# AdaLN attention and mixture-of-experts block: shared gate folded into the down weights on POOL, normalisations as two-tensor operations, and a new order of calls

**Profile.** How to read it: one execution, slowest core, us unless ns; L and a number is a source line. 1 busy time by engine, 2 the same in 40 slices (tenths; PEclk the granted TensorE clock), 3 DMA queues, 4 the chain that set the end, 5 groups by cost and what they waited for, 6 DMA issues and landing times.

```text
span 108.7 us, 2700 instructions
## 1 busy us (share of the span) xinstructions
PE 97.6 (90%) x721; PEld 89.9 (83%) x721; DVE 78.9 (73%) x353; ACT 60.8 (56%) x175; POOL 63.3 (58%) x104
## 2 busy tenths in 40 slices
PE   5999897899999999999899898999999999999500
PEld 5789796799999999999787886989899999999300
DVE  1399999999997777789889799663566566666700
ACT  0434776576649277765525855663777667763100
POOL 7937979496227354672385075356346676666750
PEclk9999999999999999999999999999999999999995
DMA  2895769999970312312032388068899401110000
GB/s 56 214 317 168 207 252 282 363 327 368 395 329 3 145 59 95 145 73 79 0 145 112 91 260 314 31 174 242 244 356 333 168 30 36 31 48 25 27 1 0
DMA packets 12022, 17.78 MB, mean 164 GB/s; under 512 B 1545, under 2 KB 10268, under 8 KB 11752
## 3 DMA queue, kind: packets, MB, share of 16 engines
q1 hardware_dynamic: 9880, 13.20, 37.6%
q0 software_dynamic: 1760, 4.21, 10.6%
q10 hardware_dynamic: 368, 0.20, 1.0%
HBM read 10.77 MB, written 6.25 MB: 157 GB/s over the span
## 4 chain that ended last, share of the span: by engine, by line
PE 63%; POOL 12%; DVE 11%; issue 4%; SPq 3%; DMA 2%; POOLq 1%; ACT 1%; DVEq 0%
PE bank L1560 15%; PE bank L1586 9%; PE bank L1531 7%; PE bank L1510 7%; PE bank L1518 6%; POOL wvog L361 3%; SPq L283 3%; PE bank L1474 3%; PE bank L1546 2%; POOL rstd L349 2%; DMA win<-table 2%; PE bank L1422 2%; PE bank L1435 2%; PE bank L1417 2%; PE bank L1448 2%
## 5 line engine op out<-in xcount | busy, mean ns | idle before, releaser
L1560 PE MATMUL bank<-xt,w_now 128*128 128x128 f32 x184 | 24.7, 277 | 0.2 <-ACT xt L602 0.2
L392 POOL DMA_INDIRECT table<-pay,pos x16 | 16.0, 1002 | 13.3 <-DVE pos L946 9.6
L409 POOL DMA_INDIRECT out<-yg,number x18 | 17.6, 978 | 10.4 <-issue 7.1
L1560 PEld LDWEIGHTS bank<-xt,w_now 128*128 128x128 f32 x184 | 22.3, 191 | 0.3 <-issue 0.3
L1061 DVE TENSOR_TENSOR acte<-bank,sge 128x256 f32<-128x256 f32 x22 | 9.3, 424 | 11.8 <-PE bank L1586 9.1
L1586 PE MATMUL bank<-wdn,acte 128*128 x92 | 14.7, 282 | 0.5 <-DVE again L1051 0.4
L609 ACT ACTIVATE sge<-bank 128x256 f32<-128x256 f32 x22 | 8.5, 384 | 11.7 <-PE bank L1560 11.7
L593 ACT COPY w_now<-wgu 128x512 f32 x23 | 13.8, 613 | 1.0 <-issue 1.0
L1586 PEld LDWEIGHTS bank<-wdn,acte 128*128 128x128 f32 x92 | 12.2, 191 | 1.4 <-issue 1.0
L388 POOL TENSOR_TENSOR rstd<-ve,mhalf 128x2 f32<-128x2 f32 x8 | 5.9, 732 | 7.6 <-DVE ve L894 7.6
L1531 PE MATMUL bank<-wdn,acts 128*128 128x128 f32 x64 | 8.8, 281 | 0.9 <-DVE acts L954 0.5
(11 more groups left out here) (176 smaller groups left out, 230.8 us busy)
## 6 DMA issues: line engine op xcount, KB each, us to landing
win<-table SPq DMA_DIRECT2D x23, 192.5 KB, 4.0
wgu<-w_gu SPq DMA_DIRECT2D x1, 2048.0 KB, 14.2
table<-fill SPq DMA_DIRECT2D x1, 1540.0 KB, 9.8
pay<-gb_all SPq DMA_DIRECT2D x2, 512.0 KB, 4.3
wdn<-w_down SPq DMA_DIRECT2D x1, 1024.0 KB, 15.0
x_all<-x SPq DMA_DIRECT2D x3, 256.0 KB, 5.1
gb_all<-gate_rows SPq DMA_DIRECT2D x1, 512.0 KB, 3.9
gabo<-gate_rows SPq DMA_DIRECT2D x1, 512.0 KB, 4.7
```

What stands on the lines that cost most here:

```text
L392: nc.gpsimd.indirect_dma_start(table, bass.IndirectOffsetOnAxis(pos[:, t:t + 1], 0), pay[:, t, lo:hi], None, element_offset=lo).then_inc(s ...
L409: nc.gpsimd.indirect_dma_start(out_rows, bass.IndirectOffsetOnAxis(at, 0), yg[:, v, :], None, bounds_check=NT * P - 1, oob_is_err=False).t ...
L1560: done = nc.tensor.matmul(to[:, n * P:(n + 1) * P], w_now[k][:, n * P:(n + 1) * P], xt[:, k * P:(k + 1) * P], start=True, stop=True)
```

**Old kernel.**

| | before |
|---|---|
| median of 3 runs | 110.44 us (110.24 to 110.72) |
| the profiled execution | 110.39 us, span 108.7 us |
| PE busy | 97.6 us (90%) |
| DVE busy | 78.9 us (73%) |
| POOL busy | 63.3 us (58%) |
| ACT busy | 60.8 us (56%) |
| chain that ended last | PE 63%, POOL 12%, DVE 11%, issue 4%, SP queue 3% |

**Computes.**

```python
# x: 8 x 256 x 128; 8 experts, F = 256; all float32
mod = (_silu(L0_c) @ L0_wmod).reshape(8, 6, 1, -1)
sa, ca, ga, sb, cb, gb = (mod[:, k] for k in range(6))
ga = (2 * (ga >= 0) - 1) * jnp.maximum(jnp.abs(ga), 0.25)
gb = (2 * (gb >= 0) - 1) * jnp.maximum(jnp.abs(gb), 0.25)
h = _layernorm(x) * (1 + ca) + sa
x = x + ga * attention(h)          # decayed linear attention with a sigmoid gate, + bo
h = _layernorm(x) * (1 + cb) + sb
shared_out = (silu(h @ shared_gate.T) * (h @ shared_up.T)) @ shared_down.T
logits = h @ gate_w.T
top_id, score = argmax(logits), sigmoid(max(logits))
# each row goes through the one expert top_id, on h * score
x = x + gb * (shared_out + routed_out)
```

**Change tried.** The gate gb of a batch is multiplied into a copy of the shared down weights (128 x 256, double buffered) on POOL, so that `down` gives gb * shared_out, and `base_of` adds x1 to it straight out of PSUM; `gated` is gone. The two normalisations and the two additions of EPS on DVE are written as `scalar_tensor_tensor` with two tensor operands. The orders of calls on POOL, ACT, DVE and PE are new; PE loses three `rest(2)` and one `busy(1)`. Orders are shown for the places where the most moves.

```diff
-        shg = [sb(f"shg{s}", [P, L]) for s in range(2)]
+        wdg = [sb(f"wdg{s}", [P, FB, D]) for s in range(2)]
...
+            def shared_weights(b):
+                if b == 0:
+                    pool.wait_ge(shared_in, 32)
+                    pool.wait_ge(gb_all_in, 16)
+                if b >= 2:
+                    pool.wait_ge(shdown_done, b - 1)
+                nc.gpsimd.tensor_tensor(wdg[b % 2][:], wdn[:, SHD:].rearrange("p (f d) -> p f d", f=FB),
+                                        gb_all[:, b:b + 1, :].to_broadcast([P, FB, D]), ALU.mult).then_inc(wdg_ready, 1)
...
             residual(0)
             residual(1)
             residual(2)
+            shared_weights(0)
             residual(3)
+            rstd(0)
+            shared_weights(1)
+            rstd(1)
             residual(4)
-            rstd(0)
             rstd1_of(6)
-            rstd(1)
             residual(5)
             rstd(2)
             residual(6)
+            rstd(3)
             residual(7)
-            rstd(3)
+            shared_weights(2)
             rstd(4)
             rows(0)
+            shared_weights(3)
+            shared_weights(4)
             rows(1)
             rows(2)
             rstd(5)
             rows(3)
+            shared_weights(5)
             rstd(6)
             rows(4)
+            shared_weights(6)
+            shared_weights(7)
             rstd(7)
...
-                nc.vector.tensor_scalar(ve1[:, lo:hi], mv1[:, lo:hi, 1], EPS, None, ALU.add).then_inc(ve1_ready, 1)
+                nc.vector.scalar_tensor_tensor(out=ve1[:, lo:hi], in0=mv1[:, lo:hi, 1], scalar=EPS, in1=onef[:, lo:hi],
+                                               op0=ALU.add, op1=ALU.mult).then_inc(ve1_ready, 1)
...
-                    done = nc.vector.tensor_scalar(xn1[s][:, t * D:(t + 1) * D], x_all[:, g, :], mv1[:, g, 0:1],
-                                                   rstd1[:, g:g + 1], ALU.subtract, ALU.mult)
+                    done = nc.vector.scalar_tensor_tensor(
+                        out=xn1[s][:, t * D:(t + 1) * D], in0=x_all[:, g, :], scalar=mv1[:, g, 0:1],
+                        in1=rstd1[:, g:g + 1].to_broadcast([P, D]), op0=ALU.subtract, op1=ALU.mult)
...
-            def gated(b):
-                s = b % 2
-                if b == 0:
-                    dve.wait_ge(gb_all_in, 16)
+            def base_of(b):
                 dve.wait_ge(shdown_done, b + 1)
-                nc.vector.tensor_tensor(shg[s][:].rearrange("p (t d) -> p t d", t=TPB),
+                nc.vector.tensor_tensor(pay[:, b * TPB:(b + 1) * TPB, BASE:BASE + D],
                                         bank[7][:, L:2 * L].rearrange("p (t d) -> p t d", t=TPB),
-                                        gb_all[:, b:b + 1, :].to_broadcast([P, TPB, D]), ALU.mult).then_inc(shg_ready, 1)
-
-            def base_of(b):
-                dve.wait_ge(shg_ready, b + 1)
-                nc.vector.tensor_tensor(pay[:, b * TPB:(b + 1) * TPB, BASE:BASE + D], x1[:, b * TPB:(b + 1) * TPB, :],
-                                        shg[b % 2][:].rearrange("p (t d) -> p t d", t=TPB), ALU.add
-                                        ).then_inc(base_ready, 1)
+                                        x1[:, b * TPB:(b + 1) * TPB, :], ALU.add).then_inc(base_ready, 1)
...
             hot_of(7)
             sums_of(7)
-            gated(7)
+            places(6)
+            shared_act(7)
+            pos_of(6)
+            base_of(6)
+            places(7)
             late(0)
+            pos_of(7)
+            late(1)
+            late(2)
+            late(3)
             base_of(7)
-            late(1)
-            places(7)
-            late(2)
-            pos_of(7)
-            late(3)
             late(4)
...
             def down(b, y_read=0):
                 s = b % 2
                 pe.wait_ge(shact_ready, b + 1)
+                pe.wait_ge(wdg_ready, b + 1)
                 if b >= 1:
-                    pe.wait_ge(shg_ready, b)
+                    pe.wait_ge(base_ready, b)
...
-                                                wdn[:, SHD + f * D:SHD + (f + 1) * D], start=(f == 0), stop=(f == FB - 1))
+                                                wdg[s][:, f, :], start=(f == 0), stop=(f == FB - 1))
...
             t2(7, h_read=8)
-            down(6, y_read=8)
+            router(7)
             gate(7)
             up(7)
-            router(7)
             rank(6, p_read=8, total_seen=1)
+            down(6, y_read=8)
+            rank(7, p_read=8, total_seen=1)
             down(7, y_read=8)
-            rank(7, p_read=8, total_seen=1)
             rest(2)
             turned(0, h2_read=8)
-            rest(2)
             gate_up(0)
             turned(1)
-            rest(2)
+            down_out(0)
             turned(2)
```

More of the change, by code:

```diff
@@ L613, in silu_out @@
                     nc.scalar.activation(sge[v % 2][:, P:F], bank[4][:, P:F], ACT.Silu).then_inc(silu_e_ready, 1)
+            bias_out()
             merge_out()
-            bias_out()
             h_out(0)
@@ L645, in _ @@
             vo_out(4)
+            h2_out(1)
             shared_silu(0)
[L647 to L650, removed]
             shared_silu(1)
             h2_out(2)
+            q_out(5)
+            score_out(0)
+            gate_out(5)
+            score2_out(0)
+            gate2_out(5)
+            xs_out(0)
+            vo_out(5)
+            shared_silu(2)
+            h2_out(3)
             score_out(1)
-            q_out(5)
             score2_out(1)
-            gate_out(5)
             xs_out(1)
[L658 to L661, removed]
             shared_silu(3)
+            h2_out(4)
             score_out(2)
@@ L665, in _ @@
             xs_out(2)
-            h2_out(4)
             h_out(6)
+            shared_silu(4)
             score_out(3)
             score2_out(3)
-            shared_silu(4)
+            xs_out(3)
+            h_out(7)
             q_out(6)
-            xs_out(3)
             gate_out(6)
@@ L675, in _ @@
             vo_out(6)
-            h_out(7)
+            score_out(4)
+            score2_out(4)
+            xs_out(4)
             q_out(7)
-            score_out(4)
             gate_out(7)
-            score2_out(4)
+            h2_out(5)
             gate2_out(7)
-            xs_out(4)
-            h2_out(5)
             vo_out(7)
-            shared_silu(5)
             score_out(5)
             score2_out(5)
+            xs_out(5)
+            shared_silu(5)
             h2_out(6)
-            xs_out(5)
-            shared_silu(6)
-            h2_out(7)
             score_out(6)
             score2_out(6)
+            shared_silu(6)
             xs_out(6)
-            shared_silu(7)
+            h2_out(7)
             weights_out(0)
             weights_out(1)
+            shared_silu(7)
+            score_out(7)
             weights_out(2)
             weights_out(3)
-            score_out(7)
             score2_out(7)
@@ L712, in _ @@
             weights_out(6)
+            silu_out(3)
             xt_out(4)
-            silu_out(3)
             weights_out(7)
             silu_out(4)
+            xt_out(5)
             weights_out(8)
-            xt_out(5)
             xt_out(6)
             silu_out(5)
+            weights_out(9)
             xt_out(7)
-            weights_out(9)
             silu_out(6)
+            xt_out(8)
             weights_out(10)
-            xt_out(8)
-            xt_out(9)
             silu_out(7)
             weights_out(11)
+            xt_out(9)
             xt_out(10)
@@ L734, in _ @@
             weights_out(13)
-            xt_out(12)
             silu_out(10)
             weights_out(14)
-            xt_out(13)
+            xt_out(12)
             silu_out(11)
             weights_out(15)
-            xt_out(14)
+            xt_out(13)
             silu_out(12)
             weights_out(16)
+            xt_out(14)
             xt_out(15)
@@ L746, in _ @@
             weights_out(17)
-            xt_out(16)
             silu_out(14)
             weights_out(18)
+            xt_out(16)
             xt_out(17)
@@ L752, in _ @@
             weights_out(19)
-            xt_out(18)
             silu_out(16)
             weights_out(20)
+            xt_out(18)
             xt_out(19)
@@ L758, in _ @@
             weights_out(21)
-            xt_out(20)
             silu_out(18)
             weights_out(22)
+            xt_out(20)
+            silu_out(19)
             xt_out(21)
-            silu_out(19)
+            silu_out(20)
             xt_out(22)
-            silu_out(20)
             silu_out(21)
@@ L772, in _ @@
             nc.vector.memset(grow[:], 0.0).then_inc(zero_ready, 1)
+            dve.wait_ge(const_step, 1)
             def stats1(b):
@@ L852, in norm2 @@
                 for t in range(TPB):
-                    done = nc.vector.tensor_scalar(xn2[s][:, t * D:(t + 1) * D], x1[:, b * TPB + t, :],
```

(201 more changed lines are left out.)

9 lines of the change are left out of this document (3 added, 6 removed).

**After the run.** Run time went up by 1.2%.

The changed kernel takes 111.84 us (median of 4 runs, 111.33 to 112.81). The kernel before, timed beside it and once earlier, has a median of 110.58 us. The ratio is 1.0115, with a 95% interval of 1.0067 to 1.0164: the change makes the kernel slower by about 1.3 us. Forecast were 108.7 us and a gain. Medians are taken over all executions, while ratios and intervals leave out those in a slower state that every kernel falls into at times, so the two need not agree exactly.

The account below looks back on a forecast made before the run. TensorE was taken as nearly full, the rest set by what releases it, so late windows must start earlier. Gains of 0.6 + 0.4 + 1.0, or 2.0 us, less some 0.3 us, gave 108.7 us, between 107.3 and 110.4 us.

Parts of the forecast that it names:

- As two-tensor operations the normalisations lose the waits for POOL, and 0.6 us comes back.: DVE normalisations beside POOL's residual additions: two-tensor form ends the mutual disturbance, returning most of TensorE's 0.70 us standstill, counted as 0.6 us.
- Gated leaves DVE, 0.4 us at the end.: DVE loses gated, 0.42 us per batch; the last stands directly ahead of the late chain, so 0.4 us is gained.
- Router(7) and rank(7) run earlier, so the late windows start 1 us sooner.: End of the batches: router(7) and rank(7) ahead of gate(7) and down(7) bring the totals about 1 us sooner.
- TensorE has room to follow.: From 60.00 to 73.10 us TensorE is busy 11.94 of 13.10 us, partly on rest matmuls, so it can follow.
- The last scatters eat 0.3 us.: Before the late windows: the last scatters must land first, which takes some 0.3 us off the 2.0 us gain.
- POOL's products fit its idle time.: On POOL: the added 128x256 products, at 0.70 us each, fit into time when it is idle.
- The way to the other side: Products delay a residual or rstd at 18 to 30 us; TensorE waits there and behind down: 111.2 us; slower 0.10.

**Why the prediction was wrong.**

**The main cause.** The loss adds up from measured steps. The new order of calls with the old operations gave a ratio of 1.0058. With the gate folding added it was 1.0066. With the two-tensor normalisations added too, which is the changed kernel, it was 1.0115. So about half of the 1.3 us is the new order and nearly all of the rest the two-tensor form; in this order the folding makes no difference that stands out of the noise. The two parts that cost were also measured apart from the rest: the order alone lies above 1 with its whole interval (1.0015 to 1.0100), and so does the two-tensor form alone in the old order (1.0066, interval 1.0035 to 1.0098). The intervals of the steps overlap, so the shares are rough. The traces give the same halves: TensorE's last matmuls start at 100.58 us before, at 101.16 us with the order alone, at 100.90 us with the folding added and at 101.21 us in the changed kernel; with the two-tensor form alone at 100.84 us.

**"As two-tensor operations the normalisations lose the waits for POOL, and 0.6 us comes back."** This is the step with the wrong sign. Before, a small EPS addition took 0.70 us beside POOL's residual additions, an addition of 128x256 right behind it took 0.41 us, and TensorE waited 0.70 us. I put the difference down to one tensor against two. But the addition that ran freely reads one input from PSUM and one from SBUF, and the new normalisations read both from SBUF. With the form alone changed, the same EPS addition was held for 0.68 us and TensorE waited 1.01 us; in the changed kernel one EPS addition took 0.71 us. Both forms are held, and the new one is slower: 497 ns a piece for the first normalisation against 467 ns in the one-tensor form with the same order. POOL's residual additions rose from 730 to 748 ns. Putting the one-tensor form back moved the last of the second transposes from 57.60 to 57.16 us. The page SBUF — State Buffer of the Trainium skill, section "Who interferes with whom", says that a VectorE instruction with two SBUF inputs contends with a GpSimd instruction that reads SBUF, and that one with at most one SBUF input outside the two-port modes does not. By that rule the two-tensor form is still held beside POOL, and the traces agree: 0.71 us against 0.15 us for the same instruction beside POOL and away from it, and 0.38 to 0.42 us at every place for the one with a PSUM input.

**"Gated leaves DVE, 0.4 us at the end."** The 3.4 us did leave DVE's list, but its busy time fell by only 1.0 us. Part went into hold-ups: the eight products on POOL read SBUF too, and DVE's small two-input operations next to them took up to 0.77 us instead of 0.17 us. The eight EPS additions of the second normalisation took 2.6 us in all instead of 1.3 us, and 2.6 us as one-tensor operations too; in the same order without the products they took 1.8 us. DVE waits less at this place than before: 0.9 us in all ahead of the base sum, where it waited 1.5 us ahead of `gated`. In the new order the folding changed the ratio from 1.0058 to 1.0066, within the noise. In the old order, with the folding alone and the last two products behind the last rstd, the ratio was 1.0153: there the products hold the normalisation behind that rstd, 1.14 us instead of 0.59 us, and TensorE waits 0.57 us for it. So the new order makes the folding cheaper, but the two together still stand above the kernel before.

**"Router(7) and rank(7) run earlier, so the late windows start 1 us sooner."** The late chain is the row of DVE operations that turns the totals into window starts. It began at 62.67 us, with the tail (the calls behind the second transpose of batch 7) in the old order under the same operations at 63.38 us, and in the kernel before at 62.95 us: the totals came 0.28 us sooner than before, not 1 us. Even that was given back. The chain took 4.66 us against 3.91 us with the old tail and 4.10 us before, and the window starts were written from 67.33 us on, against 67.29 and 67.05 us. Two calls stand inside the chain in all three kernels: base_of(7), and the first act_out, which works on the first early window. With the old tail neither waits. Now base_of(7) waits 0.27 us for down(7), which in turn had stood 0.63 us waiting for base_of(6) to free its half of the bank, and act_out waits 0.24 us for gate_up(0). The chain of work that ended last in the changed kernel (start us, us, what) shows that the totals no longer set the window starts:

```profile
62.92 1.13 PE bank L1537 x8
...
65.06 1.14 PE bank L1566 x8
...
66.64 0.42 DVE acte L1074
```

These are down(7), gate_up(0) and act_out(0). Behind them come only the last operations of the late chain. In the kernel before, the same view runs through the whole late chain, from down(7) at 61.41 us on. I counted how early the head of the chain comes, and not what the calls inside it wait for.

**"TensorE has room to follow."** It had room, but not at the places where it was needed. Between 57.5 and 67.4 us it waits 2.75 us at four calls: router(7) for its input, since down(6), which had filled that latency, was moved away; down(7); gate_up(0); and down_out(0), which was put ahead of gate_up(1) and holds it back for 1.01 us. Not all of that is loss: in this stretch TensorE stood idle for 0.94 us before and for 2.85 us now, and 1.30 us of the difference is `rest` matmuls that are gone. No run shows time gained by their removal.

**"The last scatters eat 0.3 us."** This term was not seen as such. The loads of the late windows were issued at 70.82 us instead of 70.44 us, each time about 3.1 us behind the last window address and with no wait for the scatters. But the last scatter starts at 67.27 us instead of 66.08 us: the base sum of batch 6, which the scatters of that batch need, ends at 62.68 us instead of 59.84 us, and the first of them starts at 63.48 us instead of 62.21 us. With the new operations in the old order the loads did wait 0.4 us for the scatters. So a late chain that ended 1 us sooner might have met them; no run shows it.

**"POOL's products fit its idle time."** In busy time they do: 5.9 us, and POOL went from 58% to 63%. But idle time of a shared engine is not free when its instructions hold those of another. The way to the other side that the prediction named was a residual or an rstd held up between 18 and 30 us, and a TensorE that waits behind down. The first was seen elsewhere, at 58 us, with all the new operations in the old order, where two products stood ahead of the last rstd and TensorE waited 1.16 us. In the changed kernel TensorE was even ahead between 18 and 30 us: its second transpose of batch 1 is at 25.37 us instead of 27.39 us. The wait at down(7) was seen, 0.63 us.

**What stays open.** The two traces differ by 0.94 us, the medians by 1.3 us. How the order's share splits between the tail and what lies ahead of it is not settled: the old tail alone brought the ratio to 1.0052, the old tail with one-tensor normalisations to 1.0032, and each interval overlaps its counterpart with the new tail. The traces place much of the loss ahead of the tail: at the second transpose of batch 7 the changed kernel is 0.52 us late, the order alone 0.27 us, and the changed kernel with one-tensor normalisations 0.08 us. In the last of these the first late window's load was issued at 70.38 us, 0.06 us sooner than before, but took 3.28 us to land instead of 2.55 us, and TensorE waited 0.71 us for it; why is not shown. A kernel with only base_of(7) moved behind the late chain was not tried.

**What to carry to other kernels.**

Before an operation is rewritten to avoid contention, look where each of its inputs lies, and compare it with a row of the same operands: an operation that ran freely with a PSUM input says nothing about one with two SBUF inputs. Before work goes to an idle engine, ask which instructions of the neighbour it will hold and which short latency-bound step (here rstd) will stand behind it. When the head of a critical chain is moved forward, list the calls that stand inside the chain and what each waits for, since one that waits for another engine keeps the end where it was; and ask what had filled the latency at the place that the moved call left.

**What the runs showed of the hardware.**

- One-tensor operations and those with two SBUF inputs on DVE are both held next to a POOL operation that reads SBUF: 0.70 and 0.68 us for the EPS addition of 128x4 at the same place, 0.15 us for the one at 15.5 us. The addition of 128x256 with one PSUM input took 0.38 to 0.42 us at every place, beside POOL and away from it.
- Even 128x16 operations of the routing are held next to a product on POOL, 0.77 us instead of 0.17 us, while the reduction beside them keeps its 0.17 us. Beside a scatter on POOL, in the kernel before, the `hots` operation of 128x16 took 0.18 us; beside a product it took 0.42 us.
- Away from POOL the pair of 128x128 normalisations took 0.59 to 0.60 us as `tensor_scalar` with two scalars per partition, and 0.60 to 0.61 us in the two-tensor form. The page VectorE: DVE Perf Modes of the Trainium skill, section "Mode 2×_2P — use both read ports for one tensor", has fp32 `tensor_scalar` at twice the rate of `tensor_tensor`. These rows don't show that advantage, and the measurement decides here.
